# The softmax reciprocal on 10 elements a partition, through a row in DRAM

## The edit

The sums of a slot go by four transfers from one partition each to 32 partitions of 10 elements, so that the reciprocal works on 128 x 10 elements (`inv_cols`). One transfer writes the result to a scratch row in DRAM, and two transfers spread it from there to 64 partitions each. The reciprocal moves from part 2 to part 3, the scaling from part 4 to part 0 of the next slot, its high half likewise to part 0, and its low half from part 0 to part 2. The last slot keeps the old reciprocal.

```diff
             def spread(S):
+                sp.wait_ge(small_free, n_small["sum", S] + 1)
+                for i in range(4):
+                    sp.dma_start(sum_cols[32 * i:32 * i + 32, :], sums[32 * i:32 * i + 1, :]).then_inc(sum_turned, 16)
                 sp.wait_ge(inverted, S + 1)
+                sp.dma_start(inv_dram.rearrange("a (p c) -> (a p) c", p=32), inv_cols[:, :]).then_inc(inv_rowed, 16)
+                sp.wait_ge(inv_rowed, 16 * (S + 1))
                 sp.wait_ge(o_normed, S)
                 for h in range(2):
-                    for half in range(2):
-                        row = 32 * (2 * h + half)
-                        for k in range(2):
-                            sp.dma_start(inv_all[64 * h + 32 * k:64 * h + 32 * k + 32, half, :], inv[row:row + 32, :]).then_inc(inv_spread, 16)
+                    sp.dma_start(inv_all[64 * h:64 * h + 64, :, :], inv_dram[2 * h:2 * h + 2, :].unsqueeze(0).to_broadcast([64, 2, HT])).then_inc(inv_spread, 16)
...
-                    if p == 4 and S:
-                        o_high(S - 1)
+                    if p == 0 and S >= 2:
+                        o_high(S - 2)
...
             def invert_sums(S):
-                dve.wait_ge(small_free, n_small["sum", S] + 1)
-                dve.wait_ge(inv_spread, 128 * S)
-                v.reciprocal(inv[:, :], sums[:, :]).then_inc(inverted, 1)
+                if S == SLOTS - 1:
+                    dve.wait_ge(small_free, n_small["sum", S] + 1)
+                    v.reciprocal(inv[:, :], sums[:, :]).then_inc(inverted, 1)
+                else:
+                    dve.wait_ge(sum_turned, 64 * (S + 1))
+                    dve.wait_ge(inv_rowed, 16 * S)
+                    v.reciprocal(inv_cols[:, :], sum_cols[:, :]).then_inc(inverted, 1)
...
                     if p == 0 and S >= 2:
+                        scale_output(S - 2)
+                    if p == 2 and S >= 2:
                         o_low(S - 2)
                     if p == 1 and S + 2 < SLOTS:
                         lo_part(0, S + 2)
-                    if p == 2 and S:
+                    if p == 3 and S:
                         invert_sums(S - 1)
                     if p == 3 and S + 2 < SLOTS:
                         lo_part(1, S + 2)
-                    if p == 4 and S:
-                        scale_output(S - 1)
```

More of the change, by code:

```diff
@@ L116, in build @@
         rs_1 = [place(f"rs_1{i}", [128, 5, TT], F32) for i in range(2)]
+        sum_cols = place("sum_cols", [128, 4 * HT // 128], F32)
+        inv_cols = place("inv_cols", [128, 4 * HT // 128], F32)
         nmax = place("nmax", [128, 2, 2 * TT, 2], F32)
@@ L213, in build @@
         h_dram = nc.dram_tensor("h_scratch", [B, TT, 128, D], F32, kind="Internal").ap()
+        inv_dram = nc.dram_tensor("inv_scratch", [4, HT], F32, kind="Internal").ap()
         u_dram = nc.dram_tensor("u_scratch", [128, FT * B * T], F32, kind="Internal").ap()
@@ L243, in build @@
         last_out, last_added, last_turned, last_x_ready = sem("last_out"), sem("last_added"), sem("last_turned"), sem("last_x_ready")
+        sum_turned, inv_rowed = sem("sum_turned"), sem("inv_rowed")
         inverted, inv_spread, o_normed = sem("inverted"), sem("inv_spread"), sem("o_normed")
@@ L987, in _ @@
             save_half(2 * SLOTS - 1)
+            o_high(SLOTS - 2)
             small_read(("sum", SLOTS - 1))
@@ L1251, in scale_output @@
                 else:
-                    dve.wait_ge(inv_spread, 128 * (S + 1))
+                    dve.wait_ge(inv_spread, 32 * (S + 1))
                     v.tensor_tensor(two(o_norm[:, :]), two(o_raw[S % 2][:, :]), inv_all[:, :, :], ALU.mult).then_inc(o_normed, 1)
@@ L1398, in _ @@
                 dve_slot(S)
+            scale_output(SLOTS - 2)
             o_low(SLOTS - 2)
```

## The program it belongs to

```python
scores = jnp.einsum('bqhk,bshk->bhqs', Q, K) / jnp.sqrt(d_head)
attn = jax.nn.softmax(scores, axis=-1)
out_h = jnp.einsum('bhqs,bshk->bqhk', attn, V)
h = h + jnp.einsum('bqhk,hdk->bqd', out_h, W_O) + b_O
h = h + ffn(layernorm(h))
```

## Baseline

| | before |
|---|---|
| median time (lowest, highest) | 2011.01 us (2010.57, 2017.58) |
| the profiled execution: time, span | 2011.91 us, 2010.1 us |
| TensorE busy | 1766.5 us (88%) |
| VectorE busy | 1481.5 us (74%) |
| ScalarE busy | 1140.1 us (57%) |
| GpSimd busy | 1015.0 us (50%) |

### Profiler output for the unedited kernel

How to read it: one execution, slowest core, us unless ns; L and a number is a source line. 1 busy time by engine, 2 the same in 40 slices (tenths; PEclk the granted TensorE clock), 3 DMA queues, 4 the chain that set the end, 5 groups by cost and what they waited for, 6 DMA issues and landing times.

```text
span 2010.1 us, 39689 instructions
## 1 busy us (share of the span) xinstructions
PE 1766.5 (88%) x14812; PEld 1020.5 (51%) x14812; DVE 1481.5 (74%) x2009; ACT 1140.1 (57%) x1785; POOL 1015.0 (50%) x717
## 2 busy tenths in 40 slices
PE   6998899998999999899989989998999879782079
PEld 5775444554554455455545544554554357541068
DVE  5696666678677767866786787678678656698976
ACT  0454566565656655665666566566656524797900
POOL 0034667666666666666666667666666600231000
PEclk8999999999999999999999999999999989996579
DMA  7340001000100100010010001000100100234623
GB/s 285 126 160 27 27 14 34 15 15 14 45 17 15 40 17 18 15 41 15 20 30 24 15 19 43 14 15 17 44 15 14 47 14 0 92 150 153 221 94 125
DMA packets 68496, 105.85 MB, mean 53 GB/s; under 512 B 11248, under 2 KB 51824, under 8 KB 68336
## 3 DMA queue, kind: packets, MB, share of 16 engines
q1 hardware_dynamic: 56224, 85.43, 13.2%
q10 hardware_dynamic: 10704, 12.99, 1.8%
q0 software_dynamic: 1408, 5.24, 0.8%
HBM read 51.52 MB, written 31.46 MB: 41 GB/s over the span
## 4 chain that ended last, share of the span: by engine, by line
PE 56%; issue 13%; DVE 13%; ACT 10%; POOL 3%; SPq 2%; ACTq 1%; DMA 1%; DVEq 0%; POOLq 0%
PE ps L578 13%; PE ps L564 13%; PE ps L520 8%; PE ps L607 5%; ACT probs L864 4%; PE ps L796 4%; PE ps L598 4%; PE ps L476 3%; PE ps L541 3%; DVE nmax L1229 3%; POOL psum_p L442 3%; ACT gq L1015 2%; SPq L346 2%; PE ps L589 2%; DVE o_norm L1253 1%
## 5 line engine op out<-in xcount | busy, mean ns | idle before, releaser
L864 ACT ACTIVATE probs<-ps,sc 128x640 f32<-128x640 f32 x640 | 508.3, 794 | 528.6 <-PE ps L564 528.6
L442 POOL TENSOR_TENSOR psum_p<-psum_p,probs 128x640 f32<-128x640 f32 x384 | 593.3, 1545 | 255.5 <-ACT probs L864 241.4
L1229 DVE TENSOR_REDUCE nmax<-ps 128x2 f32<-128x640 f32 x640 | 522.1, 816 | 194.1 <-PE ps L541 186.2
L578 PE MATMUL ps<-probs,v_part 128*64 128x320 f32 x2560 | 415.4, 445 | 0.0
L442 POOL TENSOR_TENSOR psum_p<-probs 128x640 f32<-128x640 f32 x128 | 202.8, 1584 | 230.4 <-ACT probs L864 230.4
L578 PEld LDWEIGHTS ps<-probs,v_part 128*64 128x64 f32 x2560 | 155.3, 136 | 161.2 <-issue 75.8
L541 PE MATMUL ps<-KH,QH 64*128 64x320 f16 x1280 | 194.4, 300 | 45.8 <-DVE nmax L1229 45.0
L564 PE MATMUL ps<-QH,KL 64*128 64x320 f16 x1280 | 192.3, 297 | 0.0
L564 PE MATMUL ps<-QH,dk_hi 64*128 64x320 f16 x1024 | 158.9, 307 | 19.3 <-ACT probs L864 14.9
L564 PEld LDWEIGHTS ps<-QH,dk_hi 64*128 64x128 f16 x1024 | 49.7, 93 | 219.8 <-ACT probs L864 111.8
L564 PE MATMUL ps<-QL,dk_hi 64*128 64x320 f16 x1024 | 153.7, 296 | 0.0
(11 more groups left out here) (211 smaller groups left out, 3430.0 us busy)
## 6 DMA issues: line engine op xcount, KB each, us to landing
inv_all<-inv SPq DMA_DIRECT2D x504, 40.0 KB, 1.9
xbuf<-x_t SPq DMA_DIRECT2D x32, 512.0 KB, 3.5
u_scratch<-ubuf SPq DMA_DIRECT2D x48, 320.0 KB, 2.2
uin<-u_scratch SPq DMA_DIRECT2D x30, 512.0 KB, 3.4
h_scratch<-h_all POOLq DMA_DIRECT2D x8, 640.0 KB, 3.9
h<-h_scratch SPq DMA_DIRECT2D x8, 640.0 KB, 4.4
h_scratch<-h SPq DMA_DIRECT2D x8, 640.0 KB, 3.5
hin<-h_scratch SPq DMA_DIRECT2D x10, 512.0 KB, 4.9
```

Of the source, the lines that this page charges most:

```text
L442: pool.tensor_tensor(dst, src, probs[:, N % RING, :, :], ALU.add).then_inc(sum_done, 1)
L578: last = mm(av[64 * h:64 * h + 64, :], v_part[S // 2 % 2][:, j, c:c + 64], probs[:, N % RING, h, :], start=j == 0, stop=j == TT - 1)
L864: fn(probs[:, N % RING, :, :], score, ACT.Exp, scale=S_SCORE).then_inc(prob_ready, 1)
L1229: v.tensor_reduce(nmax[:, S % 2, 2 * t:2 * t + 2, half], peak, op=ALU.max, axis=AX.X, negate=True).then_inc(top_free, 1)
```

## Forecast, written ahead of the run

TensorE was taken to set the pace of most attention slots, with waits for VectorE's maxima beside the second layer norm. Seven batches regaining about 3.4 us each gave 2011 - 24 = 1987 us, range 1974 to 2005.

## Measured

Run time went down by 1.3%.

The changed kernel takes 1984.70 us (median of 4 runs, 1984.47 to 1985.32) against 2010.79 us before (median of 4 runs, 2010.04 to 2017.58): a ratio of 0.9865, with an interval of 0.9849 to 0.9881. That is 26.1 us less. The profiled execution took 1984.87 us with a span of 1983.1 us.

A forecast was written before the change was run, and what follows sets the result against it.

The forecast's parts named there:

- TensorE sets the pace, except behind the layer norm: Attention stage: TensorE bounds most slots, but waits 39.4 us for VectorE's row maxima, in slots with the second layer norm.
- Two slots of a sequence in which VectorE holds TensorE up: Second layer norm's stretch: two VectorE-bound slots a batch, each losing 2 us of VectorE work, in seven batches.
- VectorE's 2 us less in each of these slots: Bound slots: reciprocal cut from 320 to 10 elements; 3.4 of 5.6 us return per batch, 7 x 3.4 = 24 us.
- 5.6 us of waiting in each of seven sequences: Attention: TensorE's 39.4 us of waiting for maxima, spread over seven batches with a layer-norm stretch, about 5.6 us each.
- The added latency, 9.8 us, fits: Sums' route through DRAM: issues and landings add 9.8 us, within about 13 us between reading the sums and using them.
- Nothing for TensorE's wait for the columns: Attention: TensorE waits 14.1 us for columns ScalarE forms from the maxima; no gain counted there.
- The strongest way to the other side: Late 40-byte pieces stall VectorE every slot; 0.3 us reaches TensorE in 63 slots: about 2030 us; slower by over 0.5%: 0.07.

## Review

### Why the prediction was right, and for a partly wrong reason

The main cause of the gain is where VectorE's reciprocal of 2.14 us stood. With the order alone changed, and VectorE's work as long as before, the sixth of a sequence's eight slots (one for each pair of heads) fell from 24.09 to 21.34 us; the changed kernel has 21.33 us. This slot is 2.8 of the 3.5 us that a sequence gained. Five kernels make a ladder:

| kernel | ratio (interval) | attention, one profile | a regular sequence | sixth slot |
|---|---|---|---|---|
| before | 1 | 1411.8 us | 179.5 us | 24.09 us |
| scaling moved to the next slot, full reciprocal still in part 2 | 0.9976 (0.9962 to 0.9990) | 1405.2 us | 178.7 us | 22.89 us |
| and the full reciprocal in part 3, low half in part 2 | 0.9925 (0.9896 to 0.9953) | 1393.4 us | 176.8 us | 21.34 us |
| the changed kernel, with an unused 1.9 us operation behind each short reciprocal | 0.9868 (0.9834 to 0.9902) | 1386.7 us | 176.4 us | 21.34 us |
| the changed kernel | 0.9865 (0.9849 to 0.9881) | 1384.4 us | 176.0 us | 21.33 us |

The ratio is to the kernel before; attention runs from the first to the last row of maxima on TensorE. By the ratios the four steps give about 5, 10, 11 and 1 of some 27 us, but the two in the middle are uncertain by some 5 us and more. A regular sequence, whose length repeats within 0.5 us in a profile, parts them better: 0.8, 2.0, 0.4 and 0.4 us. So the reciprocal's leaving part 2 is the largest step. The last two are together what its length still costs in part 3. Inverses that come late show beside that, in irregular slots: three in the profile of the third row, 3 us together. That profile is of the fastest of its five runs (1994.0 us, median 1999.3 us); whether late inverses explain the rest of the 11 us is not shown. In another order the steps share the gain otherwise: with the short reciprocal alone (10 of 320 elements, order and transfers as before) a sequence was 2.5 us shorter.

- **TensorE sets the pace, except behind the layer norm: right.** Its wait for the maxima fell from 40.7 to 23.1 us, and slots with no wait behind the norm (22.42 and 22.15 us) kept their length.
- **Two slots of a sequence in which VectorE holds TensorE up: wrong.** Most of the gain is in one. The sixth slot fell from 24.09 to 21.33 us, the fifth from 21.21 to 21.03 us.
- **VectorE's 2 us less in each of these slots bring back 3.4 of 5.6 us of waiting a sequence, 24 us in all: the size was right (3.5 us a sequence, 26.1 us), the step failed.** It counted VectorE's time as the currency. With that time put back in the new order, 119 us of it, the ratio was 0.9868 against 0.9865. Part 3, where the reciprocal stands now, has 95.2 us of waiting for ScalarE's keys, and a long operation there costs next to nothing. In part 2 it stood between two maxima for which TensorE waits, behind 2.9 us of norm steps in the part before. In the old order the short reciprocal alone gave 0.9912, and with the time put back behind it 0.9948: there VectorE's time did count, about 7 us.
- **5.6 us of waiting in each of seven sequences (39.4 / 7): too much.** Of the 39.4 us, 6.8 stand before 275 us, in the first sequence, where there is no norm of a sequence before. A later sequence has 4.3 us, and 2.2 of these went (0.57, 0.69 and 0.96 us); the rest of the 3.5 us is not in waits for the maxima. That 3.4 came so near to 3.5 is luck.
- **The added latency, 9.8 us, fits: right, but the sum was too high.** It counts an issue and then a landing, and a landing is measured from the start of its issue, so three issues stand in it twice. From the first issue to the last landing, without the wait for VectorE's turn, the trace has 3.6 us for the sums, 0.2 for the reciprocal, 1.4 for the row and 3.7 for the spread: 8.9 us. The scaling begins 3.3 us after the last landing (median). With the old transfers, the new order and the short reciprocal the time was the same (0.9864). What the prediction did not see is that the old transfers did not fit: eight issues took 6.3 us from the first to the last landing, behind a reciprocal of 2.14 us in part 2, for a scaling in part 4 that began 0.3 us after the last landing (median). It waited 23.0 us for them before, 13.5 us of that without the last two scalings, and 4.0 us after, all of it at the last two.
- **Nothing for TensorE's wait for the columns that ScalarE forms from the maxima: right.** That wait went from 14.1 to 13.2 us.
- **The strongest way to the other side, VectorE waiting for the transfers in every slot, did not come:** two waits in 63 slots, both at the end.

A delay also lengthens what it pushes. In the sixth slot the norm's two tiles in part 2 took 2.05 us before, while GpSimd added probabilities from 1202.57 to 1204.10 us, and 0.72 us after, when GpSimd had been idle and began its addition at 1182.70 us:

```profile
1202.57 1.53 POOL L442 TENSOR_TENSOR psum_p<-probs 128x640 f32<-128x640 f32 x1 [2.80 <-ACT probs L864]
```

```profile
1182.70 1.54 POOL L448 TENSOR_TENSOR psum_p<-probs 128x640 f32<-128x640 f32 x1 [2.79 <-ACT probs L870]
```

The Trainium skill (SBUF — State Buffer, "SBUF: two separate sides") says that VectorE, in some of its operations, and GpSimd share a pair of ports which the one that starts first holds for its whole instruction. The trace agrees: the 1.33 us more are nearly the 1.53 us of one GpSimd addition, and the same 2.05 us stand in the kernel that left the full reciprocal in part 2, over an addition that begins at 1196.02 us. In the old order with the short reciprocal and the unused 1.9 us operation behind it, VectorE's work in part 2 ended only 0.13 us sooner than before. The second tile then began 0.18 us ahead of GpSimd's addition instead of 0.06 us, and took 0.41 us instead of 1.74 us. (By the profile's times it began first in both cases, so at 0.06 us the rule of who starts first is not borne out.) TensorE's waits behind it fell from 0.69 and 0.96 us to 0.56 us. So about 1 us of what the sixth slot gained hangs on whether these tiles are done before that addition.

### What to carry to other kernels

Before making an operation shorter, see what its engine does right behind it. An operation in front of an idle wait costs little as far as it fits into that wait: here 1.9 us in front of a wait of 1.6 us on average (95.2 us in 61 waits) cost 0.4 us a sequence of eight slots. One between two results that the bounding engine waits for can cost more than its own share, when it pushes what follows into another engine's way. Try the move first; here the order alone gave 2.7 of the 3.5 us of a regular sequence (by the ratios 15 of 27 us), and 119 us of VectorE's work put back behind the short reciprocal cost 2 or 3 us. Look also at whether a result that travels by transfers is there when it is wanted, slot by slot.

### What the runs showed of the hardware

The reciprocal costs by its elements a partition: 2.14 us for 320, 1.90 us for 288, 0.21 us for 10, so 6.2 ns an element ((2142 - 206) / 310), where a maximum over 640 elements takes 0.82 us, 1.3 ns an element. Transfers in pieces of 40 bytes from one partition to 32 landed 1.7 us after the start of their issue, sooner than the wide rows of the kernel before (1.9 us), and 40-byte pieces into DRAM in 1.4 us.

The scaling of the same 128 x 640 elements took 0.81 to 2.19 us before; in part 0 its mean fell from 1828 to 1368 ns without a change to it. It goes with GpSimd: before, a scaling that started ahead of GpSimd's operation took 0.81 to 0.83 us, and one of 2.15 us had the last 1.46 us of an addition beside it that had started earlier. After, 46 of 63 take 1.4 us, with some 0.75 us of an earlier operation beside them. Not every operation is lengthened so: in the order alone a reciprocal that began with a GpSimd addition, at 1187.68 us, took its usual 2.14 us.
